# Four chained attention layers on eight cores: layer 0's values projected in rounded products for two pairs of heads, with its loop and its start in another order

**Profiler page.** How to read it: one execution, slowest core, us unless ns; L and a number is a source line. 1 busy time by engine, 2 the same in 40 slices (tenths; PEclk the granted TensorE clock), 3 DMA queues, 4 the chain that set the end, 5 groups by cost and what they waited for, 6 DMA issues and landing times.

```text
span 236.0 us, 5118 instructions; the slowest of 8 cores (233.3 to 236.0 us)
## 1 busy us (share of the span) xinstructions
PE 215.7 (91%) x1996; PEld 172.2 (73%) x1996; DVE 146.4 (62%) x299; ACT 147.8 (63%) x440; POOL 88.8 (38%) x90
## 2 busy tenths in 40 slices
PE   7598999999999999999999989978898989989861
PEld 3488979898898978887778878964567976645650
DVE  2257675565747551347898964347995508798863
ACT  4348687787694755223899974234795248999920
POOL 7047469484573516031669873212012400200101
PEclk9999999999999999999999999997999999999995
DMA  5646876866300000019910000000000000000001
GB/s 139 233 145 184 190 175 212 303 197 193 115 0 3 0 4 0 3 44 312 294 64 0 4 0 3 0 1 3 0 3 0 3 0 0 3 0 6 3 0 44
DMA packets 4696, 17.00 MB, mean 72 GB/s; under 512 B 704, under 2 KB 2496, under 8 KB 4032
## 3 DMA queue, kind: packets, MB, share of 16 engines
q1 hardware_dynamic: 4672, 16.68, 23.6%
HBM read 16.41 MB, written 0.26 MB: 71 GB/s over the span
## 4 chain that ended last, share of the span: by engine, by line
PE 71%; DVE 14%; ACT 6%; DMA 3%; issue 2%; POOL 2%; SPq 0%; POOLq 0%; DVEq 0%; ACTq 0%
PE ps_w L424 7%; PE ps_t L489 6%; PE ps_w L436 6%; PE ps_t L478 6%; PE ps_s L456 5%; PE ps_t L577 4%; PE ps_w L680 4%; PE ps_s L628 4%; PE ps_w L511 3%; PE ps_s L689 3%; PE ps_s L762 3%; DMA z_raw<-ctx_dram 3%; ACT probs L1599 3%; DVE probs L1140 3%; PE ps_w L689 2%
## 5 line engine op out<-in xcount | busy, mean ns | idle before, releaser
L1599 ACT ACTIVATE probs<-probs,negmax 128x128 f32<-128x128 f32 (+1 forms) x128 | 45.8, 420 | 9.6 <-DVE negmax L1148 9.5
L1795 POOL TENSOR_TENSOR probs<-probs,rsum 128x1024 f32<-128x1024 f32 (+1 forms) x16 | 29.4, 1842 | 32.2 <-DVE rsum L1005 29.7
L1544 ACT ACTIVATE probs<-ps_s,negmax 128x256 f32<-128x256 f32 x64 | 29.8, 481 | 11.2 <-DVE negmax L1000 8.5
L1148 DVE TENSOR_REDUCE negmax<-probs 128x4 f32<-128x512 f32 (+1 forms) x40 | 26.2, 673 | 0.2
L1607 ACT COPY pt<-ps_t 128x512 f32<-128x512 f32 x40 | 21.9, 580 | 4.0 <-PE ps_t L577 3.7
L577 PE MATMUL ps_t<-ident,probs 128*128 128x128 f32 x160 | 22.9, 280 | 1.5 <-ACT probs L1599 1.5
L577 PEld LDWEIGHTS ps_t<-ident,probs 128*128 128x128 f32 x160 | 17.4, 140 | 8.0 <-ACT probs L1599 4.8
L424 PE MATMUL ps_w<-z_hi,w_hi 128*128 128x256 f32 x64 | 19.0, 297 | 2.7 <-DVE z_lo L1031 2.7
L1785 POOL TENSOR_TENSOR w_lo<-w_raw,w_hi 128x1024 fp32r<-128x1024 f32 x7 | 16.6, 2375 | 11.5 <-ACT w_hi L1523 11.5
L1810 POOL TENSOR_SCALAR var_eps<-mv 128x1 f32<-128x1 f32 (+1 forms) x10 | 2.2, 221 | 48.2 <-DVE mv L1099 43.3
L1802 POOL TENSOR_TENSOR probs<-probs,rsum 128x512 f32<-128x512 f32 x16 | 16.4, 1040 | 10.2 <-DVE rsum L1176 10.2
(11 more groups left out here) (156 smaller groups left out, 489.4 us busy)
## 6 DMA issues: line engine op xcount, KB each, us to landing
w_raw<-w_dram SPq DMA_DIRECT2D x7, 768.0 KB, 6.6
m_w<-wm_dram SPq DMA_DIRECT2D x2, 2048.0 KB, 13.4
a_w<-wa_dram SPq DMA_DIRECT2D x2, 1024.0 KB, 5.8
row<-rows_dram SPq DMA_DIRECT2D x1, 1376.0 KB, 8.2
w_raw<-w_dram SPq DMA_DIRECT2D x3, 256.0 KB, 5.6
a_w<-wa_dram SPq DMA_DIRECT2D x1, 704.0 KB, 5.4
wo<-wo_t_dram SPq DMA_DIRECT2D x1, 512.0 KB, 4.1
z_raw<-x_dram SPq DMA_DIRECT2D x1, 256.0 KB, 2.6
```

Source lines behind the costliest of these rows:

```text
L1148: nc.vector.tensor_reduce(negmax[:, n % 4, half * heads:(half + 1) * heads], split_heads(layer, probs[:, n % 4, half * 512:(half + 1) * 51 ...
L1544: ins = nc.scalar.activation(probs[:, slot, j * LEN:(j + 1) * LEN], ps_s[:, n % 2, h, it * LEN:(it + 1) * LEN], ACT.Exp, bias=negmax[:, sl ...
L1599: ins = nc.scalar.activation(part, part, ACT.Exp, bias=negmax[:, n % 4, j:j + 1], scale=1.0, accum_out=psum_row[:, n % 4, j:j + 1] if laye ...
L1795: nc.gpsimd.tensor_tensor(pv, pv, rsum[:, n % 4, first:4].unsqueeze(2).broadcast_to(list(pv.shape)), ALU.mult).then_inc(probs_ready, 1)
```

**Starting point.**

| | us |
|---|---|
| median of 3 runs | 237.37 (236.62 to 237.71) |
| the profiled execution | 237.79 |
| its span, slowest core (5) | 236.0 |
| spans of the eight cores | 233.3 to 236.0 |
| busy in that span: PE, ACT, DVE, POOL | 215.7, 147.8, 146.4, 88.8 |

**Reference program.**

```python
h = einsum('od,bdl->bol', Wqkv[i], z[:, :, s:e]) + einsum('od,bdl->bol', Winj[i], u[:, :, s:e])
q, k, v = split(concatenate(chunks, 2), 3, axis=1)
prob = softmax(einsum('bndi,bndj->bnij', q + r_w_bias, k) * SCALE)
x = layernorm(Wo @ (prob @ v) + bo + z)
```

**Patch.** The values' weights get loads, buffers (four, 256 KB each) and semaphores of their own, and the rest of the weights goes in loads of 512 KB; `w_lo` is written over `w_raw`, `wv_lo` over `wv_raw`. ACT casts a pair's value weights (`round_wv`, 128x512), POOL splits them (`split_wv`, 128x512). A v piece now makes the values of two pairs, j, for one batch: 12 rounded matmuls of 256 columns, with z as the stationary and the weights of two pairs as the moving operand. There are 8 such pieces where there were 16 of 4 plain matmuls. DVE copies each in one instruction of 128x512.

```diff
-            def piece0_v(m, b):
-                dst = begin(name)
-                if m == 0:
-                    pe.wait_ge(w_first_loaded[2], 16)
+            def piece0_v(j, b):
+                dst = begin(name).rearrange("p (j g o) -> p j g o", j=CH, g=2)
+                pe.wait_ge(wv_split, 2 * j + 2)
+                two = slice(2 * j % RAW_V, 2 * j % RAW_V + 2)
                 for jt in range(CH):
                     for s in range(SRC):
-                        mm = pe.matmul(dst[:, jt * P:(jt + 1) * P], z_raw[:, s, b, jt * P:(jt + 1) * P],
-                                       w_raw[:, m % RAW, QK_BLOCKS + jt * SRC + s, :],
-                                       start=s == 0, stop=s == SRC - 1)
+                        hi = wv_hi[:, two, jt * SRC + s, :]
+                        lo = wv_lo[:, two, jt * SRC + s, :]
+                        for t, (z, w) in enumerate(((z_hi, hi), (z_lo, hi), (z_hi, lo))):
+                            mm = pe.matmul(dst[:, jt], z[:, s, b, at], w, start=s == 0 and t == 0,
+                                           stop=s == SRC - 1 and t == 2)
```

The loop on PE, and on ACT and POOL:

```diff
             for m in range(1, PAIRS - 2):
+                piece0("q", m + 2)
+                values0(2 * m - 2)
+                values0(2 * m - 1)
                 scores0(2 * m + 2)
                 scores0(2 * m + 3)
-                values0(2 * m - 2)
-                values0(2 * m - 1)
-                piece0("q", m + 2)
+                turn0(2 * m)
+                piece0_v((m + 1) // 2, (m + 1) % 2)
                 piece0("k", m + 2)
-                turn0(2 * m)
-                for b in range(B):
-                    piece0_v(m + 2, b)
                 turn0(2 * m + 1)
+            piece0_v(GROUPS - 1, 1)
...
+                copy_q0(m + 2)
+                copy_o0(2 * m - 2)
+                copy_o0(2 * m - 1)
                 if m + 3 < PAIRS:
                     round_w(m + 3)
+                copy_pt(2 * m)
                 exps0(2 * m + 2)
-                copy_o0(2 * m - 2)
-                copy_o0(2 * m - 1)
-                copy_q0(m + 2)
-                exps0(2 * m + 3, (0, 1))
+                if m + 3 < PAIRS:
+                    round_wv(m + 3)
                 copy_k0(m + 2)
-                copy_pt(2 * m)
-                exps0(2 * m + 3, (2, 3))
                 copy_pt(2 * m + 1)
+                exps0(2 * m + 3)
...
             for m in range(1, PAIRS - 2):
-                normalize(2 * m + 2)
                 if m + 3 < PAIRS:
                     split_w(m + 3)
+                normalize(2 * m + 2)
                 normalize(2 * m + 3)
+                if m + 3 < PAIRS:
+                    split_wv(m + 3)
```

VectorE splits pair 1's weights ahead of its first copies (`split_second`, 128x1024):

```diff
             dve.wait_ge(col_loaded, 16)
+            split_second()
             copy_q0(0)
             copy_k0(0)
```

The start. ctx is loaded, cast and split in two halves of 128 positions; the first weights come as source 0 (q and k) and source 1; pair 0's q and k are made together, and pair 1's follow at once, with its weights split on DVE:

```diff
             sp.dma_start(z_raw[:, 0], x.rearrange("b d l -> d b l")).then_inc(z_loaded[0], 16)
             load_first(0)
-            sp.dma_start(z_raw[:, 1], ctx_in.rearrange("b d l -> d b l")).then_inc(z_loaded[1], 16)
             load_first(1)
+            for c in range(CH):
+                at = slice(c * P, (c + 1) * P)
+                sp.dma_start(z_raw[:, 1, :, at], ctx_in.rearrange("b d l -> d b l")[:, :, at]).then_inc(z_loaded[1 + c], 16)
             sp.dma_start(col[:], cols).then_inc(col_loaded, 16)
             sp.wait_ge(w_first_loaded[0], 16)
-            load_first(2)
             load_w(1)
+            load_wv(0)
+            load_wv(1)
             sp.dma_start(ident[:], ident_in).then_inc(ident_loaded, 16)
             sp.wait_ge(w_loaded[1], 16)
             load_w(2)
+            load_wv(2)
+            load_wv(3)
...
+            def first_pieces():
+                pe.wait_ge(z_split, 1)
+                pe.wait_ge(w_first_split, 1)
+                for what in "qk":
+                    for c in range(CH):
+                        terms0(dst[what], what, 0, c, 0)
+                stay_awake(LEN)
+                pe.wait_ge(w_first_split, 2)
+                for c in range(CH):
+                    pe.wait_ge(z_split, 2 + c)
+                    for what in "qk":
+                        mm = terms0(dst[what], what, 0, c, 1)
...
-            piece0("q", 0)
-            piece0("k", 0)
+            first_pieces()
+            piece0("q", 1)
+            piece0("k", 1)
+            for n in range(B):
+                scores0(n)
             for b in range(B):
                 piece0_v(0, b)
-            for n in range(B):
-                scores0(n)
-            piece0("q", 1)
-            piece0("k", 1)
-            for b in range(B):
-                piece0_v(1, b)
+            scores0(2)
             pe.wait_ge(ident_loaded, 16)
             turn0(0)
-            scores0(2)
-            scores0(3)
             piece0("q", 2)
             piece0("k", 2)
+            scores0(3)
             turn0(1)
-            for b in range(B):
-                piece0_v(2, b)
...
+            round_z(0)
+            for k in range(SRC):
+                round_first(k)
+            for c in range(CH):
+                round_z(1 + c)
             act.wait_ge(col_loaded, 16)
+            round_w(1)
             copy_q0(0)
             copy_k0(0)
-            round_w(1)
-            exps0(0)
+            round_wv(0)
+            round_wv(1)
             copy_q0(1)
             round_w(2)
             copy_k0(1)
+            exps0(0)
+            round_w(3)
+            round_wv(2)
             exps0(1)
```

Later layers: the order of the calls is another one on every engine, and so are the banks. What of it the prediction speaks of:

```diff
             scores(1, 1, 2)
-            values_in3()
-            keys3()
+            v1(1)
...
             out_product(1, 0)
...
-            values_in2()
+            values_in3()
             values(1, 1, 1)
...
+            inner(1, 0, 0)
             values(1, 1, 3)
-            inner(1, 0, 0)
             out_product(1, 1)
...
             outer(1, 1, 0)
+            q2(0)
             outer(1, 1, 1)
-            q2(0)
             scores(2, 0, 0)
+            values_in2()
+            scores(2, 0, 1)
             l2in(1)
-            scores(2, 0, 1)
+            turn(2, 0, 0, (0,))
             q2(1)
...
+            copy_q2(1)
+            copy_v2()
             row_max(2, 0, 1, (1,))
...
             scaled(3, 0, 0, (0,))
+            row_max(3, 0, 0, (0,))
             scaled(3, 0, 0, (1,))
-            row_max(3, 0, 0, (0,))
...
             normalize1(1, 3, 1)
+            spread_k2(0, 0)
+            spread_k2(1, 0)
+            spread_k2(1, 1)
+            spread_k3(1)
             residuals1(1)
...
             copy_pt(TAIL + 2)
-            load_table(ACT.Exp, 3)
+            load_table(ACT.Gelu_apprx_tanh, 0)
             copy_pt(TAIL + 3)
             copy_o0(TAIL + 2)
-            load_table(ACT.Exp, 1)
             copy_o0(TAIL + 3)
+            load_table(ACT.Gelu_apprx_tanh, 2)
             copy_k1(0)
...
                 dst = begin(name)
-                pe.wait_ge(o_copied, number(layer, b, (U1, U2, U3)[layer - 1] - 1) + 1)
                 for t in range(2):
+                    last = t if layer == 2 else 2 * t + 1
+                    pe.wait_ge(o_copied, number(layer, b, last) + 1)
                     mm = pe.matmul(dst[:, 0:FEAT], att[:, b, t * TOK:(t + 1) * TOK], w[:, t, :], start=t == 0, stop=t == 1)
...
             def last_norm(b):
-                inverse(b)
+                dve.wait_ge(var_ready[b], n_var[b])
                 nc.vector.scalar_tensor_tensor(stage_n[:, b, :], stage_x[:, b, :], mv[:, b, 0, 0:1], row_of("gamma", FEAT),
                                                ALU.subtract, ALU.mult).then_inc(final_scaled[b], 1)
                 dve.wait_ge(final_scaled[b], 1)
+                inverse(b)
```

More of the change, by code:

```diff
@@ L226, in xattn_stack @@
         amask = sb("amask", [P, B, TOK])
-        z_loaded = [sem(f"z_loaded{k}") for k in range(SRC)]
+        z_loaded = [sem(f"z_loaded{k}") for k in range(1 + CH)]
         col_loaded = sem("col_loaded")
@@ L242, in xattn_stack @@
         wa3_loaded = sem("wa3_loaded")
-        w_first_loaded = [sem(f"w_first_loaded{k}") for k in range(3)]
+        w_first_loaded = [sem(f"w_first_loaded{k}") for k in range(2)]
         w_loaded = [sem(f"w_loaded{k}") for k in range(RAW)]
@@ L252, in xattn_stack @@
         w_split = sem("w_split")
+        second_split = sem("second_split")
+        wv_loaded = [sem(f"wv_loaded{k}") for k in range(RAW_V)]
+        wv_hi_ready = sem("wv_hi_ready")
+        wv_split = sem("wv_split")
         z_hi_ready = sem("z_hi_ready")
@@ L406, in stay_awake, with w_part, terms0 @@
                 pe.matmul(ps_s[:, 0, 0, 0:columns], zeros[:, 0:P], zeros[:, 0:columns], start=True, stop=True)
+            def w_part(part, m):
+                return w_hi[:, m % 2] if part == "hi" else w_lo[:, m % RAW]
+            def terms0(dst, what, m, c, s):
+                at, sel = slice(c * P, (c + 1) * P), 0 if what == "q" else 1
+                for t, (w, z) in enumerate((("hi", z_hi), ("lo", z_hi), ("hi", z_lo))):
```

(31 more changed lines are left out.)

396 lines of the change are left out of this document (208 added, 188 removed), and 12 rows, old and new, of the table USES.

**Outcome.** New time over old: 0.975, so faster.

The changed kernel takes 231.39 us (median of 4 runs, 230.88 to 231.44) where the kernel before took 237.53 (4 runs, 236.62 to 237.71) beside it: a ratio of 0.975, 95% interval 0.9717 to 0.9783. The forecast was 230.2 us, between 227.6 and 233.8. The profiled execution of the changed kernel took 231.42 us, 1.8 above its span.

What follows compares the result with a forecast made beforehand. TensorE, busy 215.7 of 236.0 us, was taken as the bound. Terms summed to -6.1 us: core 7 from 234.8 to 228.7, plus 1.8 around the span 230.5, adjusted to the median 230.2; range 227.6 to 233.8.

Steps and rivals of the forecast that it cites:

- The main case: Whole kernel: TensorE keeps full clock in layer 0's start and the summed gains hold; 228.0 to 232.0 us, chance 0.48.
- the rival of 0.25: Layer 0's start: the clock falls in TensorE's new gap, pair 1's 24 matmuls take 2.0 us more; 232.2 us, chance 0.25.
- The first pair and its successor: Layer 0's start: pair 0's q and k end at 10.0 us, -2.1; waiting for pair 1's weights costs net +2.3.
- The values' products: Layer 0: 12 rounded matmuls replace 16 records a pair, 1.54 us for 1.82; -2.2 for 8 pairs, -3.2 with ends.
- the ends: Layer 0's start: about four waits of TensorE before and after value pieces are covered by other work, -1.0 us.
- The queues: Layer 0's loop: added ScalarE and GpSimd work stays covered in 9.86 us rounds; a queue becoming the bound had chance 0.04.
- The full-clock sum of -6.1: All terms from layer 0's start to the last norm added, in us, on a core at full clock.
- 1.0 + 0.3 + 1.4: Layer 1 into 2: layer-3 values leave TensorE's full stretch, first MLP product goes earlier, q2 brings scores sooner; us gained.
- q2's early place: Into layer 2: q2 between the outer product's halves starts scores about 1.4 us sooner; second exponentials end 0.4 sooner.
- gives back 1.0: Layer 2: VectorE's copies of values and q2 precede a row maximum, so of 1.4 us only 0.4 lasts.
- the two end edits: Layer 3's end: last output product starts its first half before the last copies, -0.5; gamma moves ahead of 1/std's wait, -0.5.
- Core 5's fall in layer 2: Layer 2's start: core 5 loses 1.6 us at half clock after idling; filling the gap removes it, then core 7 decides.

**Why the forecast came close, and which steps of it failed.**

**The clock.** This step failed. The main case, 0.48, had TensorE at full clock in the start; the rival of 0.25 came true, with 1.4 to 2.4 us more for pair 1's 24 matmuls where I had put 2.0. The argument against it was that 2.66 us of idling ahead of 9.47 us had brought no fall. What runs here show is that cores fall after 2.07 us and keep their clock after 2.92: one gap without a fall was no evidence for another gap. The Trainium skill (TensorE: Matmul & The Clock Gate, Part 1) describes a clock that is throttled by default and released by activity. The traces agree: in the nine traced runs without zeros in the gap four to seven of the eight cores fell around it, in the two with zeros none did.

**The first pair and its successor.** Pair 0's q and k end at 10.55 us on core 5 and 10.91 on core 0, forecast 10.0. The forecast's 12.2 for before was core 5's, the latest of the eight: against its own time before core 5 gains 1.7 us, core 0 0.3, and the mean of the cores 0.8 (11.46 to 10.69), not 2.1. On core 0 all 12 matmuls of source 1 still stood behind the split that let TensorE go on at 9.24 us; I had taken the first half of ctx to be done by then, and 6 to be left. Pair 1's weights landed at 11.37 on core 5 (forecast 11.0) and 10.14 on core 0, the waits were 3.97 and 2.40 us, 3.3 on the mean of the cores, for a forecast of 3.45. The size is right, but partly by luck. The prediction held that the copies of pair 0's q and k are ready in time, and this step failed: the copy of q stands behind the split in VectorE's order, its bank is the one that pair 1 needs, and it holds TensorE for 0.72 us more. Against that the split took 1.22 us instead of 1.40, and on most cores the weights landed sooner than on core 5. No run has the copy first with all else unchanged.

**The values' products.** A pair in the loop goes from 1.82 to 1.43 us, 8 x 0.39 = 3.1, where the forecast had 2.2 without the ends. Its 0.128 us a matmul, 3.08/24, had the ends of a run in it; the matmuls start 0.119 us apart. The ends in the start come on top: from each piece's first start to the start of what follows, all value pieces on core 0 take 12.2 us after 16.2, a gain of 4.0 for a forecast of 3.2. The queues stayed covered.

**Layer 0 together.** Without a fall core 0's first scores of layer 1 came 3.8 us sooner (105.9 to 102.2), forecast 3.0 and no gain in the tail, whose order brings 0.16. Behind it are several misses that partly cancel: 1.8 less on the first pair, 0.8 more on the values, a wait 1.05 shorter than forecast. On core 5 they came 0.95 sooner (106.94 to 105.99). The full-clock sum of -6.1 was too small: core 0 gained 7.8.

**Layers 1 to 3.** 3.8 us on a core that did not fall, forecast 3.1; these are the terms that were mis-sized. By stretches, on core 2: up to layer 2's first scores 3.7 us (52.4 to 48.7), where the forecast has 1.0 + 0.3 + 1.4 = 2.7. The halved wait of the output product brings 0.5 of it, which the forecast had at nothing in layer 1, and q2's early place 0.8 instead of 1.4 (both shown); the other 2.4, forecast 1.3, was not taken apart. From there to layer 3's first scores 0.9 us are lost (33.3 to 34.2), where the forecast gives back 1.0. Behind them 1.1 us are gained (41.8 to 40.7), forecast 1.4: of the two end edits the output product brought its 0.5, the last norm 0.16 instead of 0.5, because 1/std comes later when VectorE works beside it. Core 5's fall in layer 2 is gone, as forecast.

**Why the sum was near.** 1.7 us more gain on a full-clock core and a fall that costs 1.4 to 2.4 us, with the later landings, on the cores that set the time nearly cancel: 231.39 against 230.2. That is luck, not a mechanism foreseen. With zeros in the gap and the clock kept, the change takes 229.29, and with the scores in the gap 228.13.

**What to carry to other kernels.**

A change that takes work out ahead of a load moves the wait to the next load; ask not only how long TensorE idles there but what runs behind it, since it may run at half the clock, and on the slowest core it counts in full. Where operands can't come sooner, a few matmuls of zeros in the gap are cheap: they cost an early core 1.2 us and gave the slowest 1.8. When two pieces share a bank, look at what stands ahead of the copy that frees it. Take a price from starts, not from a row's length: 1.99 us for 8 records were 8 x 0.216. And measure relative times between marks inside the trace: 0.5 us edits, lost in a time of 232 us, are plain from one scores instruction to another, if all eight cores are looked at.

**What had not been expected of the hardware.**

Two cores of one execution, with the same program, the same start (12.94 us) and the same gap (2.07 us), were granted 0.51 and 1.00 for what followed. So far as these traces tell, a fall has to be counted as a chance for each core: in the nine traced runs without zeros at least four of eight cores fell, and in eight of the nine the slowest core was a fallen one. And moving a VectorE instruction of 0.48 us into a wait for GpSimd gained 0.16 us, as GpSimd's one-column addition went from 0.22 to 0.51 us beside it, on every core of every run with that order.
